# Transfers, ScalarE's table and the order of small VectorE steps in an eight-layer decoder

### What does this kernel compute?

```python
x = x + _L0_xattn_ref(_layernorm(x), ctx_2048, mask)      # one head of 256, softmax over 512 keys
x = x + _L0_ffn_ref(_layernorm(x), ...)                   # 64 experts, top 6, capacity 128, one shared
x = x + _L1_xattn_ref(_layernorm(x), ctx_2048, ...)       # 16 heads, 4 key heads, rotary, context and causal
x = x + _L1_ffn_ref(_layernorm(x), ...)                   # ternary weights, rows quantised
x = x + _L2_xattn_ref(_layernorm(x), ctx_2048, ...)       # 8-bit projections
x = x + _L2_ffn_ref(_layernorm(x), ...)                   # ternary weights, Hadamard transform
x = x + _L3_xattn_ref(_layernorm(x), ctx_2048, ...)       # 16 heads, 4 key heads, additive mask
x = x + _L3_ffn_ref(_layernorm(x), ...)                   # 8 experts, top 2, one shared; the last sublayer
return x
```

### What does the change do?

`x` is fetched in four transfers of two tiles, each with a semaphore of its own, and the first statistics wait for each in turn; `ident` comes behind them under a semaphore that only TensorE waits for. ScalarE begins with the table set `natural_log_exp_and_others`. In the first sublayer's loop VectorE normalises tile s+2 ahead of the maximum of tile s, and takes the moments of tile s-3 ahead of the addition of tile s-2. The attention layers of 16 heads (`grouped_attention`) take the moments of the first tile of the last sequence before they wait for the last output; the expert layer that another sublayer follows takes moments two tiles at a time between its additions. The last expert layer stores the residual itself, in pieces of four, two and two tiles, and the block behind it is gone.

```diff
@@ -140,7 +140,8 @@
         ps_s = psum("ps_s", [P, 2, M])
         ps_t = psum("ps_t", [P, 2, KM, P])
         ps_o = psum("ps_o", [P, 2, 512])
-        loaded, mask_loaded = sem("loaded"), sem("mask_loaded")
+        ident_loaded, mask_loaded = sem("ident_loaded"), sem("mask_loaded")
+        x_loaded = [sem(f"x_loaded_{b}") for b in range(B)]
         ctxT_loaded, ctx_loaded = [sem(f"ctxT_loaded_{b}") for b in range(B)], [sem(f"ctx_loaded_{b}") for b in range(B)]
         kept, dropped, valid_ready = sem("kept"), sem("dropped"), sem("valid_ready")
         xn_ready, xnT_psum, xnT_ready = sem("xn_ready"), sem("xnT_psum"), sem("xnT_ready")
@@ -157,8 +158,10 @@
         @block.sync
         def _(sp):
             clear_semaphores(sp, previous)
-            sp.dma_start(resid[:], w["x"]).then_inc(loaded, 16)
-            sp.dma_start(ident[:], w["ident"]).then_inc(loaded, 16)
+            for b in range(B):
+                two = slice(b * TB, (b + 1) * TB)
+                sp.dma_start(resid[:, two, :], w["x"][:, two, :]).then_inc(x_loaded[b], 16)
+            sp.dma_start(ident[:], w["ident"]).then_inc(ident_loaded, 16)
             sp.dma_start(mask8[:], w["mask8"].broadcast_to([P, B, M])).then_inc(mask_loaded, 16)
             for b in range(B):
                 sp.dma_start(ctxT[:, :, b], w["ctxT"][:, :, b]).then_inc(ctxT_loaded[b], 16)
@@ -218,8 +221,9 @@
                 nc.vector.scalar_tensor_tensor(resid[:, t, :], ps_o[:, t % 2, 0:D], rinv[:, t:t + 1], resid[:, t, :],
                                                ALU.mult, ALU.add).then_inc(out_added, 1)
 
-            dve.wait_ge(loaded, 32)
             for t in range(T):
+                if t % TB == 0:
+                    dve.wait_ge(x_loaded[t // TB], 16)
                 nc.vector.bn_stats(stats[:, t, :], resid[:, t, :]).then_inc(first_stats, 1)
             for t in range(T):
                 dve.wait_ge(first_stats, t + 1)
@@ -230,20 +234,21 @@
             normalise(0)
             normalise(1)
             for s in range(T + 2):
+                if s + 2 < T:
+                    normalise(s + 2)
                 if s < T:
                     maximum(s)
-                if s + 2 < T:
-                    normalise(s + 2)
-                if s >= 2:
-                    add_output(s - 2)
                 if s >= 3:
                     dve.wait_ge(out_added, s - 2)
                     take_moments(dve, s - 3)
+                if s >= 2:
+                    add_output(s - 2)
             dve.wait_ge(out_added, T)
             take_moments(dve, T - 1)
 
         @block.scalar
         def _(act):
+            act.preload_act_table_set("natural_log_exp_and_others")
             ln_scalar(act)
 
             def take_xnT(t):
@@ -277,7 +282,7 @@
 
         @block.tensor
         def _(pe):
-            pe.wait_ge(loaded, 32)
+            pe.wait_ge(ident_loaded, 16)
 
             def transpose_x(t):
                 pe.wait_ge(xn_ready, t + 1)
@@ -574,6 +579,9 @@
                 nc.vector.reciprocal(rinv[:, u:u + 1], rsum[:, u:u + 1]).then_inc(rinv_ready, 1)
 
             def add_output(b, n):
+                if b == B - 1 and n > NG - TB:
+                    dve.wait_ge(y_added, b * NG + n)
+                    take_moments(dve, b * TB + n - NG + TB - 1)
                 dve.wait_ge(y_ready, b * NG + n + 1)
                 if ahead and b * NG + n == SUM_AT:
                     ahead.mean(dve, ps_m[:, D:D + 3 * PIECES])
@@ -611,8 +619,7 @@
                     if b + 1 < B:
                         project_step(b + 1, u - U)
             dve.wait_ge(y_added, B * NG)
-            for j in range(TB):
-                take_moments(dve, (B - 1) * TB + j)
+            take_moments(dve, B * TB - 1)
 
         @block.gpsimd
         def _(pool):
@@ -1102,10 +1109,10 @@
                     t = hf * HT + j
                     dve.wait_ge(y_ready, t // 2 + 1)
                     nc.vector.tensor_tensor(resid[:, t, :], ps_y[:, j, :], resid[:, t, :], ALU.add).then_inc(y_added, 1)
-                if not last_stage:
-                    for j in range(HT):
-                        dve.wait_ge(y_added, hf * HT + j + 1)
-                        take_moments(dve, hf * HT + j)
+                    if not last_stage and j % 2:
+                        for m in (t - 1, t):
+                            dve.wait_ge(y_added, m + 1)
+                            take_moments(dve, m)
 
             normalise(0)
             if softmax:
@@ -1300,6 +1307,12 @@
                         else:
                             src = src.broadcast_to([hi - lo, HP])
                         sp.dma_start(gate[lo:hi, i % GR, :], src).then_inc(gate_spread[i % GR], 16)
+            if last_stage:
+                out, stored = shared_in["out"], sem("stored")
+                for lo, hi in ((0, HT), (HT, HT + 2), (HT + 2, T)):
+                    sp.wait_ge(y_added, hi)
+                    sp.dma_start(out[:, lo:hi, :], resid[:, lo:hi, :]).then_inc(stored, 16)
+                sp.wait_ge(stored, 48)
 
 
 def capacity_moe(nc, w, resid, semaphores, shared_in):
@@ -2495,7 +2508,6 @@
         moments = [ctx.enter_context(nc.sbuf_tensor(f"moments_{n}", [P, T, 2], F32)) for n in range(2)]
         specs = [spec() for _, spec in SUBLAYERS]
         arrived = [ctx.enter_context(nc.semaphore(f"weights_arrived_{n}")) for n in range(len(specs))]
-        stored = ctx.enter_context(nc.semaphore("stored"))
 
         def room(n):
 
@@ -2544,16 +2556,11 @@
             sublayer(nc, w, resid, semaphores, {
                 "first_moments": (stats, moments[0]), "moments": moments[n % 2], "prepared": prepared, "following": ahead,
                 "next_moments": (stats, moments[(n + 1) % 2]) if n + 1 < len(specs) else None,
-                "ident": ident, "weights": (views, arrived[n], arrivals(n, views)), "prefetch": loader(n + 1, next_views)})
+                "ident": ident, "out": out, "weights": (views, arrived[n], arrivals(n, views)), "prefetch": loader(n + 1, next_views)})
             prepared_held.close()
             held.__exit__(None, None, None)
             held, views = following, next_views
             prepared, prepared_held = ahead, ahead_held
-        with nc.Block() as block:
-            @block.sync
-            def _(sp):
-                sp.dma_start(out, resid[:]).then_inc(stored, 16)
-                sp.wait_ge(stored, 16)
 
 
 # ---- launch: one core; the host only lays the arrays out as the chip's buffers have them ----
```

### What does the profiler show before the change?

How to read it: one execution, slowest core, us unless ns; L and a number is a source line. 1 busy time by engine, 2 the same in 40 slices (tenths; PEclk the granted TensorE clock), 3 DMA queues, 4 the chain that set the end, 5 groups by cost and what they waited for, 6 DMA issues and landing times. The chain is left out here.

```text
span 1903.2 us, 28623 instructions
## 1 busy us (share of the span) xinstructions
PE 1755.4 (92%) x9993; PEld 1198.4 (63%) x10004; DVE 1125.9 (59%) x2621; ACT 988.2 (52%) x1911; POOL 359.4 (19%) x370
## 2 busy tenths in 40 slices
PE   5899999999999999999688987599999999998998
PEld 3455555875885786687355654457757667576655
DVE  4532237657765774765867885866566565654422
ACT  2211137757666655765668785446466465663110
POOL 1032213004022111301110541720020100200212
PEclk9899999999999999999899998799999999998999
DMA  6044120000000000000220004040000000000210
GB/s 258 8 148 145 39 79 1 1 1 12 1 1 12 2 1 1 1 1 2 99 91 2 2 2 158 9 126 1 1 12 1 12 1 1 1 1 1 78 34 33
DMA packets 21773, 65.61 MB, mean 34 GB/s; under 512 B 2961, under 2 KB 6001, under 8 KB 19201
## 3 DMA queue, kind: packets, MB, share of 16 engines
q1 hardware_dynamic: 21632, 63.79, 9.6%
HBM read 62.43 MB, written 1.34 MB: 34 GB/s over the span
## 5 line engine op out<-in xcount | busy, mean ns | idle before, releaser
L847 PE MATMUL l1x_ps_o<-l1x_probsT,l1x_v 128*128 128x128 f32 x1408 | 178.0, 275 | 0.0
L847 PEld LDWEIGHTS l1x_ps_o<-l1x_probsT,l1x_v 128*128 128x128 f32 x1408 | 167.5, 192 | 1.4 <-issue 1.4
L731 ACT ACTIVATE l1x_probs<-l1x_ps_s,l1x_small 128x640 f32<-128x640 f32 (+1 forms) x128 | 120.1, 938 | 83.9 <-DVE l1x_small L554 82.9
L722 ACT ACTIVATE l1x_probs<-l1x_probs,l1x_small 128x640 f32<-128x640 f32 (+1 forms) x128 | 113.2, 884 | 78.6 <-DVE l1x_small L574 78.3
L552 DVE TENSOR_REDUCE l1x_small<-l1x_ps_s 128x1 f32<-128x640 f32 (+1 forms) x128 | 113.8, 889 | 60.9 <-PE l1x_ps_s L822 60.7
L847 PE MATMUL l3x_ps_o<-l3x_probsT,l3x_v 128*128 128x128 f32 x1024 | 135.6, 275 | 0.2 <-DVE l3x_probsT L570 0.2
L819 PE MATMUL l1x_ps_s<-l1x_kT,l1x_qT 128*128 128x512 f32 x256 | 133.0, 601 | 0.2
L722 ACT ACTIVATE l3x_probs<-l3x_probs,l3x_small 128x512 f32<-128x512 f32 x128 | 92.7, 725 | 73.7 <-DVE l3x_small L574 73.7
L819 PE MATMUL l3x_ps_s<-l3x_kT,l3x_qT 128*128 128x512 f32 x256 | 131.0, 593 | 0.0
L847 PEld LDWEIGHTS l3x_ps_o<-l3x_probsT,l3x_v 128*128 128x128 f32 x1024 | 124.6, 192 | 2.2 <-issue 1.4
L1234 PE MATMUL l0f_ps_u<-l0f_xnT,weights 128*128 128x512 f32 (+1 forms) x272 | 124.7, 604 | 0.0
(11 more groups left out here) (411 smaller groups left out, 3671.1 us busy)
## 6 DMA issues: line engine op xcount, KB each, us to landing
l0f_gate<-l0f_gate_rows SPq DMA_DIRECT2D x32, 256.0 KB
weights<-in_ctxT SPq DMA_DIRECT2D x10, 512.0 KB, 4.2
weights<-in_l0f_d SPq DMA_DIRECT2D x1, 2176.0 KB, 23.5
weights<-in_l0f_g SPq DMA_DIRECT2D x1, 2112.0 KB, 15.4
weights<-in_l0f_u SPq DMA_DIRECT2D x1, 2112.0 KB, 19.9
l0x_ctxT<-in_ctxT SPq DMA_DIRECT2D x4, 512.0 KB, 9.0
l0x_ctx<-in_ctx SPq DMA_DIRECT2D x4, 512.0 KB, 9.7
weights<-in_l1x_wq SPq DMA_DIRECT2D x1, 2048.0 KB, 8.2
```

The source lines that it names most:

```text
L722: nc.scalar.activation(value, value, ACT.Copy, scale=rinv[:, u:u + 1]).then_inc(shares_ready, 1)
L731: nc.scalar.activation(probs[:, x % 3, 0:keys(j)], src, ACT.Exp, bias=negmax[:, u:u + 1], scale=query_rs(u) if rope else -1.0, accum_out=r ...
L847: last = nc.tensor.matmul(ps_o[:, h, :], v[:, k, g * HD:(g + 1) * HD], probsT[:, u % 2, k, :], start=(k == 0), stop=(k == n - 1))
```

### How fast was the old version?

| what | before |
| --- | --- |
| time, median of 3 runs (lowest to highest) | 1901.49 us (1901.33 to 1902.34) |
| the profiled execution's own time | 1904.97 us |
| its span | 1903.2 us |
| PE busy | 1755.4 us, 92% of the span |
| DVE busy | 1125.9 us, 59% |
| ACT busy | 988.2 us, 52% |
| mean granted TensorE clock | 0.975 of full speed |
| first sublayer, attention with one head | 0 to about 62.5 us |
| last PE row of the trace ends | 1897.85 us |

### Faster or slower?

Change in run time: -1.3%.

| | before | after |
| --- | --- | --- |
| time, median (lowest to highest, runs) | 1901.55 us (1901.33 to 1902.34, 4) | 1878.68 us (1877.95 to 1879.06, 4) |
| the profiled execution's own time | 1904.97 us | 1877.95 us |
| its span | 1903.2 us | 1876.1 us |
| PE busy | 1755.4 us, 92% | 1749.8 us, 93% |
| DVE busy | 1125.9 us, 59% | 1126.3 us, 60% |

The ratio on record is 0.9872, 95% interval 0.986 to 0.9884; the two medians give 0.9880, inside it. The kernel is faster, by 22.9 us between the medians. The traces differ by more, 27.1 us of span, because the traced execution of before was 3.4 us longer than the median of before; over the whole study single executions of before took 1900.8 to 1906.0 us.

A forecast was written before the change was run, and what follows sets the result against it. TensorE is busy 92%, so only its idle places can win. Start 2.8, first sublayer 9.7, moments 3.0, loads 2.0 and end 2.0 sum to 19.5 us, less 1.5: 1883.5 us, 8 in 10 between 1879 and 1890.

The forecast's parts named there:

- the order: First sublayer's steps: TensorE's stop before the transposes of tile s+2 goes, six steps, 9.7 us, the largest term.
- The 1.5 us taken off: Deduction from the 19.5 us sum for waits that reappear, since VectorE nearly fills the first sublayer's shorter step.
- The start: Kernel start: statistics about 2 us earlier and the 1.28 us load between Ln and Exp gone, about 2.8 us net.
- the 0.5 us held back for it: Kernel start: some 0.5 us subtracted from 3.3 us because the first context transfer may then be waited for.
- The two loads at the turn to the second sublayer: Second sublayer's start: Ln's and Exp's table loads, 1.28 us each, go; VectorE's setup hides part, 2.0 us.
- The moments: Turns: one tile's moments leave the first sublayer's tail and both 16-headed layers, two tiles' the first expert layer: 3.0 us.
- The store: Program end: 4.3 us from store issue to span end; a quarter should take about 2.3 us, gaining 2.0 us.
- The rival that would have ended slower: First sublayer: TensorE's clock stays low, eight 4.3 us steps add some 30 us, about 1914 us; chance of slower 0.03.

### Why the direction was right and the gain was underestimated

The main cause of the 22.9 us is the order of two VectorE steps in the first sublayer: normalising tile s+2 ahead of the maximum of tile s. It is worth 10.6 us in the traces. With that order alone put back the kernel took 1891.45 instead of 1878.68 us, 12.8 us more, though in another comparison, where the kernel before took 1.5 us more too; with that order alone in the kernel before it took 1891.2 us, where before took 1903.05 us beside it. TensorE takes its queue in turn, the normalised tile is wanted in the middle of it, and the maximum that stood before the normalisation waited for scores that TensorE had only just made. The prediction had this mechanism right.

It fell short by 4.9 us: its sum was 19.5 us, of which it took off 1.5, and 22.9 were measured. Three steps failed. The order was priced by its waits alone and came out 0.9 us too small. The 1.5 us taken off were not lost. And TensorE's granted clock stood in the prediction only as a way to end slower; as a gain it was put at nothing, while behind the turn to the second sublayer alone the trace has 2.1 us of it; 2.5 of the 22.9 us are left for it when the named terms are taken off. Point by point:

- **The order was forecast as 9.7 us, the sum of six waits; it is 10.6 us in the traces.** From the end of the first scores to the start of the second sublayer the kernel after took 33.8 us, and 44.4 with the order alone put back. The wait of some 1.6 us is not all that a stop costs: four steps went from 5.94 us each on average to 4.10, so 1.84 us went, 7.4 in the four. The row counts the wait from the end of the transposes ahead of it, a modelled end. Without a stop the next transposes begin 0.44 us after the start of those, which is 0.16 us before that end, and the readout then starts 0.22 instead of 0.27 us behind them. The first two steps gave the other 3.3 us.
- **1.5 us were taken off for waits that would reappear, as VectorE nearly fills the shorter step. In the steady steps none did**: TensorE's next scores begin 4.10 us after the last, with no wait in between, and VectorE is busy for 2.8 to 3.7 us of that. One new wait came in the second step, 0.62 us for ScalarE's exponential; it is already in the 3.3 us of the first two steps.
- **The start (2.8 us forecast) gave 3.1 us in the trace.** Statistics began at 3.93 instead of 5.89 us, and the table load between Ln and Exp went. With the table choice taken out again the first normalisation came 1.20 us later. In this trace the context was there in time, so that the 0.5 us held back for it wasn't needed, but that was luck: in the trace with the first expert layer's moments put back, whose start is the same, the first scores waited 0.73 us for it. In the four traces with the four transfers and without that load the first scores began at 10.14 to 10.80 us, instead of 13.24.
- **The two loads at the turn to the second sublayer (2.0 us forecast) gave 1.98 us.**
- **The clock behind that turn wasn't in the sum.** TensorE idled 3.5 instead of 5.9 us there, and its granted clock over the next 15.5 us was 0.78 instead of 0.56. Between the normalisation at that turn and the last additions of that sublayer the trace is 2.1 us shorter, with the same work. With TensorE kept busy through the turn by extra transposes the clock stayed at 1.00, and that sublayer took 2.6 us less than in the changed kernel. With the table loads back the clock was 0.67 and the sublayer took 1.1 us more, so about half of the 2.1 us comes with the loads. The other half isn't tied to them: with the order alone changed, both loads in place and the same 5.9 us idle, the clock was 0.67 too, and why isn't known.
- **The moments were about right**: 1.05 us at the end of the first expert layer (1.2 forecast), 0.4 us at the end of the first sublayer (0.6), 0.52 and 0.53 us at the ends of the two 16-headed layers (0.6 each); 2.5 us of 3.0.
- **The store was forecast as 2.0 us and gave 2.2**: from TensorE's last row to the end of the span it went from 5.35 to 3.2 us.
- **The rival that would have ended slower, TensorE's clock low through the first sublayer, didn't come.** The first scores took 3.00 us and the second 1.88. (Its eight steps of 4.3 us make 34 us, not some 30.)

The terms that the prediction named come to 20.4 us: 10.6 for the order, 3.1 for the start, 2.0 for the loads, 2.5 for the moments and 2.2 for the store. All but 0.2 of the 27.1 us between the traces are these, 2.1 behind the turn, 1.5 in the first two scores (3.54 and 2.89 us before, 3.00 and 1.88 after) and 2.85 in the third sublayer's first 16 multiplications; in all three TensorE took less time for the same work. Between the medians 22.9 us leave 2.5 for the three together. Which of them the untraced executions had isn't known, as both traced executions of before took 1905 us, some 3.5 us over the median of 1901.55. So the share of the clock in the 22.9 us is a remainder, and not measured.

What stays open: the third sublayer's first 16 multiplications took 9.95 us in both traces of before and 7.10 after, but no run ties this to the change. The reorderings of moments in the first sublayer and in the 16-headed layers, the four transfers of x and the store in pieces weren't run by themselves; their prices are read from the two traces.

### What carries over to other kernels?

When an engine's queue is strictly in turn, look at what a second engine waits for in the middle of its own queue, and put the small step that feeds it ahead of the large wait, not behind: here a 0.4 us normalisation held back TensorE for 1.6 us in each step. Price such a stop by the whole step with and without it (1.84 us here), not by the wait that the row shows. At a turn between stages read the granted clock behind TensorE's idle time too: where a stretch at half clock follows, a shorter turn can give back more than the turn's own time. Here the two table loads were worth 2.0 us at the turn and about 1.1 us more behind it. But don't count on it: the same idle time was followed by different clocks in different kernels.

### What did the runs show of the hardware?

- The Trainium skill, "ScalarE: Activation LUTs", section "Table sets: the hidden batching unit", has Ln and Exp together in `natural_log_exp_and_others`, so that Ln and then Exp need one load. The traces agree only where that set is chosen by name: without it there were two loads, at 0.73 and 10.02 us; with it one, at 0.73 us, and none again until Tanh at 54.95 us. That last load is new: without the choice there was none at Tanh.
- A table set stays in place over the end of a block: with the set chosen in the first sublayer, Ln and Exp at the start of the second needed no load (47.10 and 47.34 us). A load cost its 1.28 us and no more: Exp began 1.29 us after the load did (8.12 to 9.41 us), and 0.24 us after Ln without one.
- TensorE's granted clock fell at the turn to the second sublayer in every traced kernel but the one in which extra transposes filled it. The Trainium skill, "TensorE: Matmul & The Clock Gate", Part 1, says that "the default state is throttled, and activity releases the throttle"; that run, 1.00 instead of 0.78, agrees. How far it fell didn't go by the idle time alone: after 5.9 us idle the clock over the next 15.5 us was 0.56 in the kernel before and 0.67 with the order alone changed.
- At the turn to the third sublayer TensorE's idle time doesn't tell whether the clock falls: after 3.25 us idle the same 16 multiplications took 7.11, 8.80 or 9.95 us, and after 2.2 us idle 7.10 or 8.80 us. Two traces of the kernel before agreed on it (9.95 us in both). What decides it wasn't found.
- A granted clock that reads 1.00 at the start of a trace didn't mean full speed: in the trace of before it reads 1.00 from 13.2 to 19.1 us, while four 128x512 multiplications took 3.54 us, against 1.88 us later at the same reading.
